# Moving the hand-overs of a fused attention and MLP layer: four up-weight buffers, another bank turn, earlier residual blocks, two late V tiles

**Trace summary.** One profiled execution on the slowest core, in us unless ns is written; L12 is line 12 of the kernel. 1 busy time (PEld: TensorE's weight loads), 2 busy tenths in 40 slices (PEclk: granted clock), 3 DMA queues, 4 the chain that ended last, 5 costly groups with the idle time before them and its releaser, 6 DMA issues.

```text
span 2533.6 us, 43447 instructions; the slowest of 8 cores (2521.8 to 2533.6 us)
## 1 busy us (share of the span) xinstructions
PE 2383.1 (94%) x17616; PEld 1324.7 (52%) x17616; DVE 602.2 (24%) x1366; ACT 525.8 (21%) x888; POOL 138.1 (5%) x261
## 2 busy tenths in 40 slices
PE   2468999999999999899899999999999999999999
PEld 2345776667777766644344444444444444444444
DVE  4624333343433333326310000110000110000000
ACT  4402333333333333335200000000000000000000
POOL 1011010000001000100000000000000000000000
PEclk9969999999999999999999999999999999999999
DMA  9977555545444541662434444443443439555520
GB/s 232 239 132 125 89 87 90 102 81 109 85 89 90 108 76 39 126 195 75 83 69 82 73 78 82 85 83 70 80 79 72 84 67 174 117 108 118 116 67 34
DMA packets 60144, 252.57 MB, mean 100 GB/s; under 512 B 7728, under 2 KB 8240, under 8 KB 45616
## 3 DMA queue, kind: packets, MB, share of 16 engines
q0 software_dynamic: 37008, 184.76, 41.7%
q1 hardware_dynamic: 22944, 65.03, 7.8%
HBM read 405.15 MB, written 16.78 MB: 167 GB/s over the span
## 4 chain that ended last, share of the span: by engine, by line
PE 84%; DMA 9%; DVE 4%; issue 1%; ACT 1%; SPq 0%; DVEq 0%; ACTq 0%; POOL 0%; POOLq 0%
PE PS L905 34%; PE PS L921 17%; PE PS L607 10%; PE PS L621 7%; PE PS L700 4%; DMA ARENA<-ARENA 4%; DMA ARENA<-xtok 3%; PE PS L793 2%; PE PS L830 2%; PE PS L801 2%; DMA ARENA<-wmod 2%; PE PS L679 1%; PE PS L753 1%; DVE ARENA L1130 1%; PE PS L634 1%
## 5 line engine op out<-in xcount | busy, mean ns | idle before, releaser
L905 PE MATMUL PS<-ARENA 128*128 128x512 bf16 x4096 | 886.6, 380 | 7.7 <-ACT ARENA L1015 7.7
L905 PEld LDWEIGHTS PS<-ARENA 128*128 128x128 bf16 x4096 | 401.2, 98 | 493.0 <-issue 11.4
L921 PE MATMUL PS<-ARENA 128*128 128x512 bf16 x2048 | 442.2, 379 | 0.0
L607 PE MATMUL PS<-ARENA 128*128 128x512 bf16 x1440 | 345.2, 381 | 0.0
L921 PEld LDWEIGHTS PS<-ARENA 128*128 128x128 bf16 x2048 | 200.4, 98 | 241.6
L999 ACT ACTIVATE ARENA<-PS 128x512 bf16<-128x512 f32 x352 | 210.2, 598 | 471.1 <-PE PS L801 316.4
L1324 DVE TENSOR_TENSOR ARENA<-ARENA,PS 128x512 bf16<-128x512 bf16 x128 | 88.0, 688 | 780.3 <-ACT ARENA L1049 780.3
L621 PE MATMUL PS<-ARENA 128*128 128x128 bf16 x4096 | 256.0, 220 | 0.0
L1049 ACT ACTIVATE ARENA<-PS 128x512 bf16<-128x512 f32 x128 | 76.4, 598 | 788.9 <-PE PS L905 788.5
L621 PEld LDWEIGHTS PS<-ARENA 128*128 128x128 bf16 x4096 | 237.8, 98 | 2.5 <-issue 0.5
L607 PEld LDWEIGHTS PS<-ARENA 128*128 128x128 bf16 x1440 | 133.0, 98 | 129.4 <-issue 3.2
(11 more groups left out here) (106 smaller groups left out, 1264.2 us busy)
## 6 DMA issues: line engine op xcount, KB each, us to landing
ARENA<-wu POOLq DMA_DIRECT2D x64, 1024.0 KB, 7.8
ARENA<-wmod POOLq DMA_DIRECT2D x96, 512.0 KB, 12.8
ARENA<-wl POOLq DMA_DIRECT2D x32, 1024.0 KB, 9.0
ARENA<-wqkv POOLq DMA_DIRECT2D x48, 512.0 KB, 10.1
ARENA<-xtok SPq DMA_DIRECT2D x16, 1024.0 KB, 18.4
ARENA<-ARENA SPq DMA_DIRECT2D x96, 128.0 KB, 3.6
ARENA<-wo POOLq DMA_DIRECT2D x16, 512.0 KB, 21.0
ARENA<-xoT SPq DMA_DIRECT2D x16, 512.0 KB, 11.4
```

The lines of the kernel that those rows point to most:

```text
L607: mm = e.matmul(bank(F_BANK[t]), wqkv_sb[:, n % 2, part, dc, :], hT[:, dc, i * 512:(i + 1) * 512], start=(dc == 0), stop=(dc == NDC - 1))
L905: mm = e.matmul(bank(2 * ((k + 2) % 4) + proj), wu_sb[:, hc % 3, proj, dc, :], h2[:, hf, dc, :], start=(dc == 0), stop=(dc == NDC - 1))
L921: mm = e.matmul(bank((2 * dc + hf + 4) % 8), wl_sb[u % 8][:, hl, :], act_at(part * 32 + hl)[:, hf * 512:(hf + 1) * 512], start=(part == 0 ...
```

**Old kernel.**

| what | value |
|---|---|
| time, median of 3 runs | 2534.44 us (2532.37 to 2534.79) |
| the profiled execution's own time | 2535.14 us |
| its span on the slowest core (core 1) | 2533.6 us |
| spans of the 8 cores | 2521.8 to 2533.6 us |
| TensorE busy | 2383.1 us, 94% |
| TensorE's share of the chain that ended last | 84% |
| up stage (line 905), idle of TensorE in it | 886.6 us busy, 7.7 us idle |
| Wo tiles (line 700), idle of TensorE before them | 117.8 us busy, 6.2 us idle |
| first window products of a head (line 827), idle in 950 to 1230 us | 7.6 us in 3 waits, the longest 3.1 us |
| granted TensorE clock, 1035 to 1052 us, and 1052 to 1085 us | 0.91, and 0.99 |
| granted TensorE clock, 1085 to 1110 us, and 1190 to 1230 us | 0.86, and 0.87 |
| DMA share, 1035 to 1085 us | 0.96 |

**Reference program.**

```python
# layer 0 (adaln), x is (4, 2048, 2048)
mod = (_silu(c) @ wmod).reshape(4, 6, 1, -1)
sa, ca, ga, sb, cb, gb = (mod[:, i] for i in range(6))
ga = (2 * (ga >= 0) - 1) * jnp.maximum(jnp.abs(ga), 0.25)   # gb the same way
h = _layernorm(x) * (1 + ca) + sa
x = x + ga * attn(h, Wq, Wk, Wv, Wg, Wo)     # 16 heads; compressed, selected and window attention, gated
h = _layernorm(x) * (1 + cb) + sb
x = x + gb * ffn(h, w_gating, w_linear)      # gelu(h @ w0) * (h @ w1) @ w_linear, hidden 8192
```

**Patch.**

- The up weights get a fourth buffer, and the up stage does four tiles of token half 0 (not three) before the first tile of half 1. The first down-weight block is loaded when up channel block 60 is done, not at block 32, since its old place is the fourth buffer.
- Wo tiles from 8 on take the banks in another turn: tile 8 starts in a bank of the scores (4 or 5) and no longer in bank 6, so that it waits for the last scores' exponentials and not for the residual of tile 6.
- xoT block 6 is asked for after the V tiles of head 15, and blocks 7 and 8 after the last scores; before, all from 6 on waited for the last transposed head output.
- V tiles 1 and 3 of head 15 (keys 512 to 1023 and 1536 to 2047) move from the fillers of head 14 to slots 0 to 5 of head 15. The two that stay are spread over the same slots as the four before. The block means of V of head 15 move from slot 1 to slot 6, and the loads that waited for V tile 3 (Wo blocks 4 to 15, xoT blocks 3 to 6) wait for it at its new place.

```diff
+LATE_V = [("V", H - 1, 1), ("V", H - 1, 3)]
+LATE_SLOTS = 6
 def _long_tiles(h):
     n = h + 1
     if n == H:
-        return []
+        return LATE_V
+    qk = [("Q", n, 0), ("Q", n, 1), ("K", n, 0), ("K", n, 1), ("K", n, 2), ("K", n, 3)]
+    if n == H - 1:
+        return qk + [("V", n, 0), ("V", n, 2)]
+    return qk + [("V", n, 0), ("V", n, 1), ("V", n, 2), ("V", n, 3)]
...
-    at = {1: [("VC", h, 0)], 11: [("OT", h, 0)]}
+    at = {1 if h < H - 1 else LATE_SLOTS: [("VC", h, 0)], 11: [("OT", h, 0)]}
...
+    slow = 2 if h == H - 2 else 1
+    costs = [COST[t[0]] * (slow if t[0] == "V" else 1) for t in tiles for _ in range(N_MM[t[0]])]
...
-WO_BANK = [6 + u % 2 if u < 8 else (6, 7, 4, 5)[u % 4] for u in range(32)]
+_ot = F_BANK[("OT", H - 1, 1)]
+WO_BANK = [6 + u % 2 if u < 8 else (9 - _ot, _ot, 6, 7)[u % 4] for u in range(32)]
...
-UP_ORDER = [(hc, hf) for hf in range(2) for hc in range(3)] + \
-           [(hc, hf) for hc in range(3, NHC) for hf in range(2)]
+UP_ORDER = [(hc, hf) for hf in range(2) for hc in range(4)] + \
+           [(hc, hf) for hc in range(4, NHC) for hf in range(2)]
...
-    wu_sb = V_(DD, [128, 3, 2, NDC, 128], BF16)
+    wu_sb = V_(DD, [128, 4, 2, NDC, 128], BF16)
...
+        e.wait_ge(s_full, NSL * (H - 1))
+        load_xo(6)
+        e.wait_ge(s_full, NSL * H)
+        load_xo(7)
+        load_xo(8)
         e.wait_ge(f_full, NF)
-        for dc in range(6, NDC):
+        for dc in range(9, NDC):
             load_xo(dc)
...
         e.wait_ge(wo_ps, 18)
         load_up(2)
+        e.wait_ge(wo_ps, 20)
+        load_up(3)
...
-            if hc == 32:
-                e.wait_ge(h2_rdy, 32)
-                load_down(0)
-        for u in range(1, 4):
+        for u in range(4):
             e.wait_ge(up_ps, UP_NO[(60 + u, 1)] + 1)
             load_down(u)
...
+            elif u == 8:
+                e.wait_ge(p_rdy, NSL * H)
             else:
-                e.wait_ge(p_rdy, NSL * H)
                 e.wait_ge(f_evA, ACT_NO[("OT", H - 1, 1)])
...
-                    e.wait_ge(f_evV, DVE_NO[("V", h, 3)])
+                    e.wait_ge(f_evV, DVE_NO[("V", h, 3 if h < H - 1 else 2)])
+                elif g == 1 and h == H - 1:
+                    e.wait_ge(f_evV, DVE_NO[("V", h, 3)])
...
-            if k == 3:
+            if k == 4:
                 e.wait_ge(h2_rdy, 32)
             if k >= 4:
                 e.wait_ge(act_rdy, k - 3)
```

More of the change, by code:

```diff
@@ L161, in _long_tiles @@
     if n == H:
-        return []
-    return [("Q", n, 0), ("Q", n, 1), ("K", n, 0), ("K", n, 1), ("K", n, 2), ("K", n, 3),
-            ("V", n, 0), ("V", n, 1), ("V", n, 2), ("V", n, 3)]
+        return LATE_V
[3 more added lines that the diff above has]
+    return qk + [("V", n, 0), ("V", n, 1), ("V", n, 2), ("V", n, 3)]
 def _small_at(h):
     n = h + 1
-    at = {1: [("VC", h, 0)], 11: [("OT", h, 0)]}
+    at = {1 if h < H - 1 else LATE_SLOTS: [("VC", h, 0)], 11: [("OT", h, 0)]}
     if h < 13:
@@ L190, in _pace @@
     tiles = _long_tiles(h)
-    costs = [COST[t[0]] for t in tiles for _ in range(N_MM[t[0]])]
+    slow = 2 if h == H - 2 else 1
+    costs = [COST[t[0]] * (slow if t[0] == "V" else 1) for t in tiles for _ in range(N_MM[t[0]])]
     ends = [int(x) for x in np.cumsum([N_MM[t[0]] for t in tiles])]
     total = sum(costs)
+    nsl = NSL if h < H - 1 else LATE_SLOTS
     counts, done_at, i, acc = [], {}, 0, 0.0
@@ L196, in _pace @@
         n0 = i
-        while i < len(costs) and (acc < total * (p + 1) / NSL - 1e-6 or p == NSL - 1):
+        while i < len(costs) and (acc < total * (p + 1) / nsl - 1e-6 or p >= nsl - 1):
             acc += costs[i]
@@ L326, in build_nc @@
     xo_ld = [sem(f"xo_ld{i}") for i in range(NDC)]
-    wu_ld = [sem(f"wu_ld{i}") for i in range(3)]
+    wu_ld = [sem(f"wu_ld{i}") for i in range(4)]
     wl_ld = [sem(f"wl_ld{i}") for i in range(8)]
@@ L440, in build_nc @@
     act_hi = V_(B, [128, 32, OT], BF16)
-    WL_OFF = [DD + 24576, DD + 8192, DD + 16384, DD] + [C + 8192 * i for i in range(4)]
+    WL_OFF = [DD + 8192 * i for i in range(4)] + [C + 8192 * i for i in range(4)]
     wl_sb = [V_(o, [128, 32, 128], BF16) for o in WL_OFF]
@@ L561, in load_up @@
         def load_up(hc):
-            e.dma_start(out=wu_sb[:, hc % 3], in_=wu[hc]).then_inc(wu_ld[hc % 3], 16)
+            e.dma_start(out=wu_sb[:, hc % 4], in_=wu[hc]).then_inc(wu_ld[hc % 4], 16)
         e.wait_ge(rope_done, 3 * H)
@@ L573, in load_down @@
                         ).then_inc(wl_ld[u % 8], 16)
-        for hc in range(3, NHC):
-            e.wait_ge(up_ps, UP_NO[(hc - 3, 1)] + 1)
+        for hc in range(4, NHC):
+            e.wait_ge(up_ps, UP_NO[(hc - 4, 1)] + 1)
             load_up(hc)
-            if hc == 32:
-                e.wait_ge(h2_rdy, 32)
-                load_down(0)
-        for u in range(1, 4):
+        for u in range(4):
             e.wait_ge(up_ps, UP_NO[(60 + u, 1)] + 1)
@@ L860, in tensor_program @@
                         pass
-                for _ in range(PACE[h][0][p] if h < H - 1 else WO_COUNT[p]):
+                for _ in range(PACE[h][0][p] + (WO_COUNT[p] if h == H - 1 else 0)):
                     next(stream)
@@ L892, in tensor_program @@
         for k, (hc, hf) in enumerate(UP_ORDER):
-            e.wait_ge(wu_ld[hc % 3], 16 * (hc // 3 + 1))
+            e.wait_ge(wu_ld[hc % 4], 16 * (hc // 4 + 1))
             if k == 0:
@@ L904, in tensor_program @@
                 for dc in range(NDC):
-                    mm = e.matmul(bank(2 * ((k + 2) % 4) + proj), wu_sb[:, hc % 3, proj, dc, :],
+                    mm = e.matmul(bank(2 * ((k + 2) % 4) + proj), wu_sb[:, hc % 4, proj, dc, :],
                                   h2[:, hf, dc, :], start=(dc == 0), stop=(dc == NDC - 1))
```

**Effect.** Change in run time: -0.58%.

The changed kernel takes 2519.0 and 2520.1 us in two timed executions, against 2534.61 us (median of 4, 2532.37 to 2535.60) for the kernel before on the same chip: a ratio of 0.9942, 95% interval 0.9923 to 0.9962, or 14.7 us less. Executions in which one die, or both, ran at a lower clock throughout, two of the four timed ones of the changed kernel among them, are left out of every number here. The profiled execution took 2520.1 us; its slowest core is core 3.

What follows compares the result with a forecast made beforehand. TensorE was taken to bound the kernel, with the change only filling its idle stretches between 1010 and 1230 us. Gains of 2 + 7.7 + 5.3, 15 us, gave 2520 us, range 2514 to 2528.

Steps and rivals of the forecast that it cites:

- Start of the Wo tiles: Wo tile 8's 6.16 us residual wait and slow matmuls: both the bank turn and early load remove them, about 7.7 us gained.
- The later Wo loads: Strongest way to a slower time: later Wo and xoT loads land after their tiles, TensorE waits 20 us and more; slower 0.05.
- Start of the up stage: A fourth tile of about 6.9 us covers the 7.72 us wait for half 1 of h2; 4.5 to 6.5 us gained.
- Heads 14 and 15: Late V tiles fill head 15's 3.11 us wait; head 14's block-score wait grows some 2.4 us; net about 2 us gained.
- the 1.5 us of low clock counted as saved: Head 15, after the 3.11 us wait for head 14's combine: filling it may save about 1.5 us of low clock.

**Why the prediction was right, and where its terms were off.**

The prediction was 2520 us, within 2514 to 2528; the timed executions took 2519.0 and 2520.1 us. The gain, 14.7 us, is waits of TensorE made shorter in three places (11.0 us) and less time at the lower clock behind them (3.7 us), while its work stays the same. The predicted terms of 2, 7.7 and 5.3 us measured 2.1, 7.7 and 4.9 us as stretches of the eight cores' traces. The main cause is the second, 7.7 us: Wo tile 8 no longer waits (6.16 us before) for the residual of tile 6, which waited for block 6 of the old residual (xoT), since that block is now asked for early. The mechanism was foreseen in the second and third place; that the first term came out so near is luck, and so is the sum to 0.3 us.

**Start of the Wo tiles, 7.7 us predicted, 7.7 us measured.** The stretch from the last transposed head output to the first up tile went from 105.9 to 98.2 us. The prediction said that the other turn of the banks and the early load both take the wait away. That holds only for the load in the kernel as it stands: with the old turn of the banks put back the stretch stayed at 98.3 us, and with the old place of the loads put back it was 105.4 us. The turn of the banks does suffice, 98.2 us without the early loads, if the V tiles are early too. That kernel, with the V tiles and the loads both put back, took 2524.4 us in one execution, against 2538.2 us for the kernel before on its chip: nearly the whole gain comes without either part.

**The later Wo loads.** The prediction's way to a slower time was that loads, delayed by the late V tiles, land after the tiles that need them. This was the real danger of the change, though not for the Wo weights, which it had priced as landing ahead of their tiles. With both Wo parts put back and the V tiles late, TensorE waited 13.15 us for xoT block 6 where the kernel before waited 6.16 us, and the whole kernel took 1.0015 (0.9983 to 1.0047) of the time before: the loss there was about as large as the gains in the other two places. The block needed 12.2 us from the request to its use instead of 5.2 us, since the Wo and up weights held 83.8% of the DMA engines meanwhile and the xoT queue 17.4%. Asking for blocks 6 to 8 early gives them the time that the crowded engines need; the prediction counted this part as one of two ways to the same 7.7 us and did not see that the late V tiles make it necessary.

**Start of the up stage, 4.5 to 6.5 us predicted, 4.9 us measured.** A fourth tile of 6.9 us was to cover the 7.72 us wait, and the fifth tile to wait some 3 us for the first product behind the table load and gelu. The wait is 3.53 us, and ScalarE's and VectorE's timelines of the changed kernel show that chain:

```profile
1210.74 0.82 ACT L1038 ACTIVATE ARENA<-ARENA 128x512 bf16<-128x512 bf16 x1 [0.58 <-DVE ARENA L1324]
1211.58 1.28 ACT L1072 ACT_TABLE_LOAD   x1
1212.87 1.09 ACT L1072 ACTIVATE ARENA<-PS 128x512 bf16<-128x512 f32 x2
...
1213.57 1.28 DVE L1347 TENSOR_TENSOR ARENA<-ARENA,PS 128x512 bf16<-128x512 bf16 x2 [2.92 <-ACT ARENA L1072]
```

The last h2 block ends at about 1211.6 us, the table load takes 1.28 us, the first gelu and product 1.5 us, and the fifth tile starts at 1214.40 us. The Trainium skill gives about 1283 ns for a table load (ScalarE: Activation LUTs, section What ACT_TABLE_LOAD costs), and the trace agrees with 1.28 us. The gain is 4.2 us of waiting (7.72 less 3.53) and about 0.7 us of low clock, so most of the low clock stayed: after the wait of 3.53 us, 65 matmuls took 15.88 us, about 1.8 us over the full pace of 0.216 us each. With the old order put back, and the four buffers kept, the wait was 7.69 us and the stretch to the end 1340.1 us against 1335.5: the order gains, not the buffer.

**Heads 14 and 15, 2 us predicted, 2.1 us measured, by other terms than predicted.** Two late V tiles were to fill a wait of 3.11 us and lose 2.4 us ahead of the block scores. In fact they filled 2.1 us of it (1.02 us were left) and lost 0.9 us (1.37 became 2.27 us), because the copy that swaps the halves of K for the rotary embedding, on which VectorE's operands for the block scores depend, was also in use sooner, 2.43 us after its request where it had been 3.94. The prediction took that time as fixed. It isn't: in the kernel before a DMA packet of instructions held up the end of the copy, as the last section shows. So the waits give 1.2 us here. The other 0.9 us are clock, and the 1.5 us of low clock counted as saved are not steady: of two cores with the same waits, one kept the full clock and took 73.2 us for the stretch, the other had 0.72 and 0.76 of it in the windows behind the waits and took 76.0 us. With the V tiles put back alone the stretch took 76.9 us, but the whole kernel's ratio to the kernel before, 0.9941, can't be told from 0.9942. That the late V tiles make the kernel faster is thus shown for their stretch (1.8 us in the mean, 1.1 to 1.5 us of it between cores of the same clock) and open for the time.

**What to carry to other kernels.**

When an engine waits for a transfer, look at which transfers are asked for around it: moving compute later also moves the loads that wait for its buffers, and here a move worth 1.8 us would have cost 7.7 us through the loads it pushed into another queue's way. Two remedies of one wait are not additive: putting each back alone, and then together with the move that made it necessary, shows which of them carries it. Where cores start a stage at different times, compare stretches inside each core, over all cores, and gains far below the spread of the whole time become readable.

**What the runs showed of the hardware that was not expected.**

A single DMA packet of instructions held up a small copy and with it TensorE. The copy between SBUF partitions that swaps the halves of K is asked for by the sync queue, and VectorE goes on when it has landed. In the changed kernel, with 14 V matmuls in a slot:

```profile
1010.57 0.58 SPq L502 DMA_DIRECT2D ARENA<-ARENA  x1
...
1013.00 0.69 DVE L1144 TENSOR_TENSOR ARENA<-ARENA 128x1024 bf16<-128x1024 bf16 x1 [6.53 <-DMA ARENA<-ARENA]
```

With the late V tiles put back, 28 in a slot:

```profile
1016.38 0.60 SPq L500 DMA_DIRECT2D ARENA<-ARENA  x1
...
1020.57 0.69 DVE L1142 TENSOR_TENSOR ARENA<-ARENA 128x1024 bf16<-128x1024 bf16 x1 [8.31 <-DMA ARENA<-ARENA]
```

That is 2.43 us against 4.19 us from the request to the use. On all eight cores it was 2.4 to 2.5 us in the changed kernel, 3.5 to 4.2 us in the kernel before and with the late V tiles put back. In both kernels the swap is two copies of 128 KB, and no weights or residuals are under way beside it. The DMA queues of the slower one, from 1017.0 to 1018.4 us, and below from 1018.4 to 1020.1 us (packets, MB, share of 16 engines):

```profile
q1 hardware_dynamic: 154, 0.25, 78.0%
q8 instruction: 1, 0.02, 7.1%
...
q1 hardware_dynamic: 5, 0.01, 3.1%
```

By the trace's packet records, the one packet of queue 8 holds 16 KB of instructions and lasts 1.59 us, from 1017.68 to 1019.27 us. Four 2 KB packets of the copy are left by then and start as it ends; all others had been moved 2.0 us after the request, as in the changed kernel. It is the same on all 24 cores of the three traces with the V tiles early: the instruction packet starts 1.1 to 1.8 us after the request, four packets of the copy are left, and the first of them starts within 0.02 us of its end. On the 40 cores of the five traces with the V tiles late it starts 1.8 to 2.5 us after the request, and no packet of the copy is held up. So it is not the V stream itself that slows the copy. Why the packet comes later there is not shown. An execution has 147 of them for TensorE's 35,232 matmuls and weight loads; if they bring TensorE's program (an estimate from these counts, one for about 240), fewer V matmuls ahead of the copy put the next one off.

Two queues did not share the DMA engines' time evenly: in 12 us in which both had loads under way, GpSimd's had 83.8% and the sync engine's 17.4%. They moved 251 and 153 packets, so that the longer packets of GpSimd's queue, about 0.64 us against 0.22 us (estimates from these numbers), make most of the difference.
